# The first batch of a conditioned residual kernel: identity by DMA, transposed h from a product of its own, first weights in halves

**Profile.** How to read it: one execution, slowest core, us unless ns; L and a number is a source line. 1 busy time by engine, 2 the same in 40 slices (tenths; PEclk the granted TensorE clock), 3 DMA queues, 4 the chain that set the end, 5 groups by cost and what they waited for, 6 DMA issues and landing times.

```text
span 311.9 us, 6579 instructions
## 1 busy us (share of the span) xinstructions
PE 296.5 (95%) x2444; PEld 295.3 (95%) x2444; DVE 209.4 (67%) x354; ACT 170.3 (55%) x267; POOL 24.2 (8%) x27
## 2 busy tenths in 40 slices
PE   0799799999999999999999999999999999999995
PEld 0789799999999999999999999999999999999995
DVE  0087983798648882778737984579737886378625
ACT  2169563686248742587337762586435862386521
POOL 0000761000010000100010000100010000100010
PEclk9999999999999999999999999999999999999999
DMA  5958396364153615255162633445052641310001
GB/s 155 275 143 298 106 308 213 93 200 138 50 154 104 201 64 150 68 171 182 34 152 71 198 117 96 106 148 209 19 154 76 202 134 34 101 36 0 2 0 34
DMA packets 47838, 38.95 MB, mean 125 GB/s; under 512 B 17364, under 2 KB 38612, under 8 KB 47828
## 3 DMA queue, kind: packets, MB, share of 16 engines
q1 hardware_dynamic: 47828, 38.81, 41.1%
HBM read 34.87 MB, written 3.93 MB: 124 GB/s over the span
## 4 chain that ended last, share of the span: by engine, by line
PE 90%; issue 4%; DVE 4%; POOL 0%; ACT 0%; POOLq 0%; DVEq 0%; ACTq 0%
PE up_lin L597 28%; PE up_gate L597 28%; PE down L606 28%; PE front L574 3%; PE up_lin L635 2%; DVE wi_split L474 1%; DVE prod_split L481 1%; DVE prod L494 1%; PE down L574 1%; PE down L663 0%; POOL gate_in L334 0%; DVE tT_split L441 0%; DVE x_split L436 0%; ACT gate_row L403 0%; DVE part L540 0%
## 5 line engine op out<-in xcount | busy, mean ns | idle before, releaser
L597 PE MATMUL up_gate<-hT_split,wi_split 128*128 128x256 f32 x768 | 102.7, 283 | 2.0 <-DVE prod L494 1.9
L597 PE MATMUL up_lin<-hT_split,wi_split 128*128 128x256 f32 x768 | 102.7, 283 | 0.0
L597 PEld LDWEIGHTS up_gate<-hT_split,wi_split 128*128 128x128 f32 x768 | 96.7, 192 | 2.4 <-DVE prod L494 2.1
L597 PEld LDWEIGHTS up_lin<-hT_split,wi_split 128*128 128x128 f32 x768 | 96.7, 192 | 0.2 <-DVE wi_split L474 0.2
L606 PE MATMUL down<-wo_split,prod_split 128*128 128x256 f32 x768 | 93.5, 283 | 0.0
L606 PEld LDWEIGHTS down<-wo_split,prod_split 128*128 128x128 f32 x768 | 92.7, 192 | 0.0
L384 ACT ACTIVATE prod<-up_gate 128x512 f32<-128x512 f32 x64 | 38.3, 599 | 54.4 <-PE up_gate L597 45.1
L494 DVE TENSOR_TENSOR prod<-up_lin,prod 128x512 f32<-128x512 f32 x64 | 44.2, 690 | 33.2 <-PE up_lin L597 27.7
L474 DVE TENSOR_TENSOR wi_split<-raw,wi_split 128x1024 fp32r<-128x1024 f32 x36 | 45.7, 1275 | 1.6 <-ACT wi_split L369 1.5
L481 DVE TENSOR_TENSOR prod_split<-prod,prod_split 128x512 fp32r<-128x512 f32 x64 | 46.1, 721 | 0.7
L374 ACT CAST prod_split<-prod 128x512 fp32r<-128x512 f32 x64 | 39.2, 613 | 9.0 <-DVE prod L494 9.0
(11 more groups left out here) (57 smaller groups left out, 122.1 us busy)
## 6 DMA issues: line engine op xcount, KB each, us to landing
raw<-in_L_cond_Wi_dram SPq DMA_DIRECT2D x32, 512.0 KB, 4.5
raw<-in_L_cond_Wo_dram SPq DMA_DIRECT2D x16, 512.0 KB, 4.0
x_sb<-in_x_dram SPq DMA_DIRECT2D x8, 256.0 KB, 2.7
raw<-in_L_cond_sWi_dram SPq DMA_DIRECT2D x4, 512.0 KB, 7.4
out_dram<-out_sb SPq DMA_DIRECT2D x16, 128.0 KB, 1.7
T_blocks<-in_L_cond_T_dram SPq DMA_DIRECT2D x56, 32.0 KB, 2.3
h_spill<-h_blocks SPq DMA_DIRECT2D x28, 64.0 KB, 1.8
hT_blocks<-h_spill SPq DMA_DIRECT2D x7, 256.0 KB, 2.7
```

What stands on the lines that cost most here:

```text
L597: last = nc.tensor.matmul(bank[:, j, :], wi_split[m][:, net, l, c, f * P:(f + 1) * P], hT_split[:, r, c, :], start=i == 0, stop=i == len(t ...
```

**Timings so far.**

- time, median of 3: 313.53 us
- the profiled execution's own span: 311.9 us
- TensorE matmul busy: 296.5 us (95%)
- VectorE busy: 209.4 us (67%)
- ScalarE busy: 170.3 us (55%)
- GpSimd busy: 24.2 us (8%)
- chain that ended last: PE 90%, issue 4%, VectorE 4%

**Computes.**

```python
# x (8, 256, 256); T (100, 256, 256); D_MODEL 256, D_FF 1024, 5 experts; all float32
x = x + einsum('bij,bjk->bik', T[itok_B_1_98 - 1], x)           # h
share_out  = (gelu(h @ sWi0) * (h @ sWi1)) @ sWo                # tanh gelu
expert_out = the same with Wi0, Wi1, Wo [itok_B_0_2] of the batch's label
gate_in = concatenate([expert_out[:, 0], share_out[:, 0]], axis=-1)
w = softmax(relu(gate_in @ g0) @ g1, axis=-1)
out = h + expert_out * w[:, 0] + share_out * w[:, 1]
```

**Patch.** The identity is a constant in DRAM and comes by a DMA issued second; GpSimd no longer makes it, but runs one small partition_all_reduce at its start. T and the identity are summed in PSUM as T is turned (`turn_T0`), so that T + 1 stands for T; transposed h then is a product with x (`hT_product`), and h itself another, without an add. The first two weight pieces are loaded, split and awaited in halves of 256 columns (`quarter`); the low parts of piece 1 are GpSimd's. The expert pieces are split one tile earlier, GpSimd has seven pieces in place of four. g0 is loaded later, turned by TensorE after tile 5, and copied by ScalarE at tile 6 in place of tile 0. The filler matmuls are 5, 3 and none in place of 10, 2 and 2.

```diff
--- before.py
+++ after.py
@@ -1,4 +1,5 @@
 import concourse.bass as bass
+import numpy as np
 from concourse import mybir
 from contextlib import ExitStack
 
@@ -36,17 +37,18 @@
 
 
     PIECES = 6
-    FILL = (10, 2, 2)
+    FILL = (5, 3, 3)
 
 
     BLK = 32
 
     TURN_T, SPLIT_T = {"first": 0, "middle": 2}, {"first": 2, "middle": 4}
     H_TILE = 6
-    POOL_PIECES = ((0, 4), (0, 5), (1, 4), (1, 5))
+    POOL_PIECES = ((0, 3), (1, 1), (0, 4), (0, 5), (1, 3), (1, 4), (1, 5))
     Q = P // BLK
     WI_HALF0, WI_HALF1, WO = (0, 1), (2, 3), (4, 5)
 
+    eye = nc.inline_tensor(np.eye(P, dtype=np.float32), "eye").ap()
     h_spill = nc.dram_tensor("h_spill", (Q, Q, BLK, DC * SC * BLK), FP32, kind="Internal").ap()
 
     with ExitStack() as ctx:
@@ -62,7 +64,8 @@
 
         steps_sb = sb("steps_sb", [1, B], INT32)
         labels_sb = sb("labels_sb", [1, B], INT32)
-        ident = sb("ident", [P, P])
+        ident_split = sb("ident_split", [P, P], FP32R)
+        ident = ident_split[:, :].bitcast(FP32)
         ones = sb("ones", [P, 1])
         act_warm = sb("act_warm", [P, 1])
         g0_sb = sb("g0_sb", [P, 2 * DC, D])
@@ -110,7 +113,7 @@
         spare = ps("spare", [P, SC, D])
 
 
-        turned0, h_rows0, g0T = (front, spare), down, down
+        turned0, hT0, h_rows0, g0T = (front, spare), down, (front, spare), down
 
 
         steps_landed, labels_landed = sem("steps_landed"), sem("labels_landed")
@@ -120,7 +123,10 @@
         hi_done = [sem(f"hi{k}_done") for k in range(PIECES)]
         piece_split = [sem(f"piece{k}_split") for k in range(PIECES)]
         gelu_warm_done, exp_warm_done = sem("gelu_warm_done"), sem("exp_warm_done")
-        ones_made, ident_made, ident_zeroed = sem("ones_made"), sem("ident_made"), sem("ident_zeroed")
+        ones_made, ident_landed, library_loaded = sem("ones_made"), sem("ident_landed"), sem("library_loaded")
+        first_landed = [sem(f"first{m}_landed") for m in range(2)]
+        first_hi_done = [sem(f"first{m}_hi_done") for m in range(2)]
+        first_split = [sem(f"first{m}_split") for m in range(2)]
         tT_ready, x_hi_done, tT_hi_done = sem("tT_ready"), sem("x_hi_done"), sem("tT_hi_done")
         T_blocks_landed, T_turned = sem("T_blocks_landed"), sem("T_turned")
         h_turned, h_spilled, hT_landed = sem("h_turned"), sem("h_spilled"), sem("hT_landed")
@@ -166,13 +172,21 @@
             a = FPH if k in WO else DC
             return raw[k][:, :].rearrange("p (a n) -> p a n", a=a)
 
+        def quarter(ap, q):
+
+            return ap[:, :, q * HALF // 2:(q + 1) * HALF // 2]
+
+        def hT0_rows(kc):
+
+            return hT0[kc][:, 0, :]
+
         def pieces_before(kind, b):
 
 
 
             if kind == "first":
-                return {0: [(0, 2), (0, 3)], 2: [(1, 0)], 3: [(1, 1), (0, 4)], 4: [(1, 2), (0, 5)], 5: [(1, 3)],
-                        6: [(1, 4)], 7: [(1, 5)]}
+                return {0: [(0, 2), (0, 3)], 1: [(1, 0)], 2: [(1, 1), (0, 4)], 3: [(1, 2), (0, 5)], 4: [(1, 3)],
+                        5: [(1, 4)], 6: [(1, 5)]}
             return {t: [(b + 1, k)] for t, k in ((0, 0), (1, 1), (2, 2), (3, 3), (4, 4), (6, 5))}
 
         def is_first(n):
@@ -208,10 +222,14 @@
         @block.sync
         def _(sp):
             sp.dma_start(steps_sb[:, :], itok_t.rearrange("(o b) -> o b", o=1)).then_inc(steps_landed, 16)
+            sp.dma_start(ident, eye).then_inc(ident_landed, 16)
+            sp.dma_start(x_sb[:, :, :], x[0:1, :, :].rearrange("o (c p) d -> p (o c) d", p=P)).then_inc(x_landed, 16)
             sp.dma_start(labels_sb[:, :], itok_e.rearrange("(o b) -> o b", o=1)).then_inc(labels_landed, 16)
 
             def load_x(b):
                 wait(sp, h_done, b)
+                if is_first(b - 1):
+                    sp.wait_ge(x_lo_done, 1)
                 sp.dma_start(x_sb[:, :, :], x[bass.ds(b, 1), :, :].rearrange("o (c p) d -> p (o c) d", p=P)
                              ).then_inc(x_landed, 16)
 
@@ -262,12 +280,17 @@
             def expert_of(b):
                 return sp.value_load(labels_sb[0:1, bass.ds(b, 1)], min_val=0, max_val=N_EXPERTS - 1)
 
-            load_x(0)
+            def load_first(q):
+
+                for m, src in enumerate((sWi0, sWi1)):
+                    sp.dma_start(quarter(raw_view(m), q),
+                                 src[:, q * HALF // 2:(q + 1) * HALF // 2].rearrange("(c p) n -> p c n", p=P)
+                                 ).then_inc((first_landed, raw_landed)[q][m], 16)
+
             sp.wait_ge(steps_landed, 16)
             load_T(0)
-            for k in WI_HALF0:
-                load_piece(0, k)
-            sp.dma_start(g0_sb[:, :, :], g0.rearrange("(c p) n -> p c n", p=P)).then_inc(g0_landed, 16)
+            load_first(0)
+            load_first(1)
             for k in WI_HALF1:
                 load_piece(0, k)
             load_T(1)
@@ -280,6 +303,7 @@
                 load_piece(0, k)
             for k in WI_HALF1:
                 load_piece(1, k, label)
+            sp.dma_start(g0_sb[:, :, :], g0.rearrange("(c p) n -> p c n", p=P)).then_inc(g0_landed, 16)
             sp.dma_start(g1_sb[:, :, :], g1.rearrange("(c p) n -> p c n", p=P)).then_inc(g1_landed, 16)
             for k in WO:
                 load_piece(1, k, label)
@@ -314,12 +338,19 @@
         @block.gpsimd
         def _(pool):
             nc.gpsimd.memset(ones[:, :], 1.0).then_inc(ones_made, 1)
-            nc.gpsimd.memset(ident[:, :], 0.0).then_inc(ident_zeroed, 1)
-            pool.wait_ge(ident_zeroed, 1)
-            nc.gpsimd.affine_select(out=ident[:, :], in_=ident[:, :], compare_op=ALU.not_equal, fill=1.0, base=0,
-                                    pattern=[[-1, P]], channel_multiplier=1).then_inc(ident_made, 1)
-
-
+            pool.wait_ge(ones_made, 1)
+            nc.gpsimd.partition_all_reduce(lmax[:, :], ones[:, :], P, bass.bass_isa.ReduceOp.add
+                                           ).then_inc(library_loaded, 1)
+
+
+            def first_lo(q):
+                pool.wait_ge((first_hi_done, hi_done)[q][1], 1)
+                nc.gpsimd.tensor_tensor(quarter(piece_dst(True, 1, LO), q), quarter(raw_view(1), q),
+                                        quarter(piece_dst(True, 1, HI), q).bitcast(FP32), ALU.subtract
+                                        ).then_inc((first_split, piece_split)[q][1], 1)
+
+            first_lo(0)
+            first_lo(1)
             for n, k in POOL_PIECES:
                 pool.wait_ge(hi_done[k], n + 1)
                 nc.gpsimd.tensor_tensor(piece_dst(is_shared(n), k, LO), raw_view(k),
@@ -390,7 +421,7 @@
                     if t == SPLIT_T.get(kind):
                         x_hi(b + 1)
                         T_hi(b + 1)
-                    if kind == "first" and t == 0:
+                    if kind == "first" and t == H_TILE:
                         for m in range(DC):
                             act.wait_ge(g0T_ready, m + 1)
                             nc.scalar.copy(g0T_sb[:, m, :], g0T[m][:, :, :].rearrange("p a d -> p (a d)")
@@ -414,15 +445,22 @@
             act.wait_ge(ones_made, 1)
             nc.scalar.activation(act_warm[:, :], ones[:, :], ACT.Gelu_apprx_tanh).then_inc(gelu_warm_done, 1)
             act.wait_ge(gelu_warm_done, 1)
+            def first_hi(q, m):
+                act.wait_ge((first_landed, raw_landed)[q][m], 16)
+                nc.scalar.copy(quarter(piece_dst(True, m, HI), q), quarter(raw_view(m), q)
+                               ).then_inc((first_hi_done, hi_done)[q][m], 1)
+
             x_hi(0)
             for r in range(SC):
                 act.wait_ge(of_half(r, tT_ready), 1)
                 nc.scalar.copy(rows0(tT_split, HI, r), turned_rows0(r)).then_inc(of_half(r, tT_hi_done), 1)
-            piece_hi(0, 0)
-            for r in range(SC):
-                act.wait_ge(of_half(r, hT_ready), 1)
-                nc.scalar.copy(rows0(hT_split, HI, r), turned_rows0(r)).then_inc(of_half(r, hT_hi_done), 1)
-            piece_hi(0, 1)
+            first_hi(0, 0)
+            first_hi(0, 1)
+            for kc in range(DC):
+                act.wait_ge(of_half(kc, hT_ready), 1)
+                nc.scalar.copy(hT_split[:, HI, kc, :], hT0_rows(kc)).then_inc(of_half(kc, hT_hi_done), 1)
+            first_hi(1, 0)
+            first_hi(1, 1)
             over_batches(act, batch)
 
 
@@ -552,16 +590,21 @@
                 dve.wait_ge(of_half(r, tT_hi_done), 1)
                 nc.vector.tensor_tensor(rows0(tT_split, LO, r), turned_rows0(r), f32(rows0(tT_split, HI, r)),
                                         ALU.subtract).then_inc(of_half(r, tT_lo_done), 1)
+            def first_lo(q):
+                dve.wait_ge((first_hi_done, hi_done)[q][0], 1)
+                nc.vector.tensor_tensor(quarter(piece_dst(True, 0, LO), q), quarter(raw_view(0), q),
+                                        f32(quarter(piece_dst(True, 0, HI), q)), ALU.subtract
```

(79 more changed lines are left out.)

**Predicted.** The prediction took the kernel to be bound by a serial start, with TensorE nearly gapless from 19.09 us. Its terms, -8 + 3.5 + 1 - 1.5 = -5 us, led to a stated 308.3 us, range 305.3 to 311.3.

**Outcome.** Slower: a run takes 1.7% more time than it did.

The changed kernel took 318.63 us (median of 4 runs, 317.93 to 320.86) against 313.62 us for the kernel before in the same comparison (median of 4). The ratio is 1.0166, with a 95% interval of 1.0124 to 1.0208: it is slower by 5.0 us, where 5.2 us less was forecast. The profiled execution has a span of 317.0 us (before 311.9).

A forecast was written before the change was run, and what follows sets the result against it.

The forecast's parts named there:

- The earlier start: Start of batch 0: identity by DMA, half the filler, transposed h from a product; first tile near 11 us, 8 us saved.
- The landing of the expert weights: Expert weights, issued at about 16 us instead of 18.49, only 2.5 us sooner, land at about 19 to 20 us.
- likeliest case: Expert weights land 3.5 us after issue, at about 19 to 20 us; the forecast 308.3 us goes with it.
- strongest case against: Weights land 6.8 us after issue, ScalarE waits stop tiles, GpSimd's slow splits come last: 8 us lost, 314.5 us; slower 0.05.
- The waits it causes: ScalarE splits expert weights before tile 1's GELU; TensorE waits near tile 3, shortly at tiles 4 to 6: about 3.5 us lost.
- GpSimd's longer list: Three more pieces on GpSimd relieve busy VectorE and spare most of TensorE's 1.98 us idle from 31 to 43 us: 1.5 saved.
- Turning g0 between tiles: Turning g0 between tiles of batch 0 costs 1 us.
- The prediction's own terms: Start -8, waits for expert weights +3.5, turning g0 +1, GpSimd's longer list -1.5: sum -5 us.

**Why the prediction was wrong.**

**The main cause.** The kernel got slower because two things met that apart cost 3 to 4 us each and together 10.7 us, more than the 8.0 us of the earlier start. The expert weights landed much too late for that start, and were awaited on ScalarE ahead of the GELU of tile 1; and GpSimd, with its longer list, ran three splits in one row just when VectorE was clearing what had piled up, so that three of VectorE's subtractions took 2.90, 2.86 and 3.35 us instead of 0.68, 0.69 and 1.22 us. That is 6.5 us more ahead of the multiplication for which TensorE then waited 5.74 us. A table of four kernels with the early start shows it, times in us (the kernel before: 313.62):

| | seven pieces on GpSimd | none on GpSimd |
|---|---|---|
| expert splits one tile earlier (as changed) | 318.63 | 311.03 |
| order of the splits as before | 311.60 | 307.88 |

The early order costs 3.1 us without GpSimd (311.03 - 307.88), GpSimd's pieces cost 3.7 us without the early order (311.60 - 307.88), and both together cost 10.7 us, 3.9 us more than the sum. With the changed order and list kept, but two expert pieces not loaded at all (ScalarE split what lay in the buffers, so that two expert tiles use shared weights), the kernel took 308.60 us: with nothing to await there, the collapse does not come. The 308.60 us may hold some gain from 1 MB less of transfers too.

**The earlier start: right.** The prediction had the first tile of batch 0 near 11 us instead of 19.1, by the identity from DMA, a shorter filler and transposed h from a product. The identity landed by 2.89 us, the product of x started at 7.98 us, the first tile at 11.13 us. 8.0 us were gained there.

**The landing of the expert weights: too early in the forecast.** The forecast of their issue near 16 us was right (16.20 us, held by the T blocks' 6.85 us in the queue). Landing was put at 19 to 20 us; ScalarE got piece (1, 0) at 22.49 us, 6.27 us after its issue in the chain of waits. The profile before had a median of 6.8 us from issue to landing for the eight loads of expert Wi pieces that it issued up to 45 us; the prediction took 3.5 us for its likeliest case, without a reason, and kept the 6.8 for the strongest case against. This is the first step that failed.

**The waits it causes: 3.5 us foreseen, 8.7 us more than before came, and slow products behind them.** TensorE waited 0.57, 4.63 and 5.74 us before tiles 2, 3 and 5, 10.9 us in all. Its products right behind the two long stops ran at a granted clock of 0.50 to 0.53. From the starts in the timeline, tile 3 took 4.3 us and tile 5's two products 4.7 us, where tile 2 behind its short wait took 3.1 us: some 2.8 us more that no term of the sum had. The prediction treated each wait as a delay by itself, not as something that bunches the other engines' work and lets the clock fall.

**GpSimd's longer list: the sign was wrong.** This is the second step that failed. The prediction credited it with 1.5 us, because VectorE was busy 11.28 of 12 us between 31 and 43 us in the kernel before, and fewer pieces would relieve it. Of that busy time 3.8 us was no work, but two stretched subtractions. In the kernel before, with GpSimd at work beside them, one took 2.31 us that takes 0.68 us elsewhere, and one of a whole piece 3.43 us in place of 1.22. TensorE's idle time, which the longer list was to spare, comes right behind them:

```profile
30.69 6.10 POOL L325 TENSOR_TENSOR wo_split<-raw,wo_split 128x1024 fp32r<-128x1024 f32 x2 [21.56 <-ACT wo_split L369]
...
32.20 2.31 DVE L481 TENSOR_TENSOR prod_split<-prod,prod_split 128x512 fp32r<-128x512 f32 x1
...
34.43 3.43 DVE L474 TENSOR_TENSOR wi_split<-raw,wi_split 128x1024 fp32r<-128x1024 f32 x1
...
38.52 1.69 PE L597 MATMUL up_gate<-hT_split,wi_split 128*128 128x256 f32 x12 [1.94 <-DVE prod L494]
```

With only the three added pieces taken off GpSimd again, the changed kernel took 313.96 us: they had cost 4.7 us, not saved 1.5. With no whole piece on GpSimd, VectorE did seven more and the time fell by 7.6 us.
**Turning g0 between tiles: right.** 1 us was foreseen, 0.87 us is in the chain.

**The account.** From the first tile to the down products of batch 0 the kernel before took 27.2 us (19.09 to 46.27) and the changed one 40.2 us (11.13 to 51.36). These 13.0 us more, less the 8.0 us of the start, are the 5.1 us of the spans. Of the 13.0, 10.9 - 2.2 = 8.7 us are longer waits (2.2 are those of the kernel before, 1.94 and 0.25), about 2.8 us the half clock, 0.9 us g0; the rest, about 0.6 us, is not assigned. The prediction's own terms add up to -5.0 us and so to 308.5 us, 0.2 us above the time that it stated. Its strongest case against, 314.5 us, named late weights and slow splits on GpSimd, but only as much as would cancel the gain, and slower had a chance of 0.05.

**What stays open.** Why the runs with only GpSimd's list put back spread over 5.8 us was not found; it would fit with a clock that falls in most of them, as the shortest (310.69 us) had a granted clock of 1.000, the profiled one (313.25 us) 0.995 and the other eight 0.987 to 0.989. In the one profile of each kernel, ScalarE got expert piece (1, 0) at 22.49 us in the changed kernel, and at 21.02 to 21.87 us in the five kernels with order, list or both altered. Whether that difference comes from the edits or from the execution was not tested, and it may hold a part of the 3.9 us. Loading the expert pieces ahead of the T blocks, which would attack the trigger itself, was not tried.

**What to carry to other kernels.**

When a start is moved forward, ask for each transfer that follows whether it moves as far: here TensorE came 8 us sooner and the weights were issued only 2.3 us sooner (16.20 for 18.49 us). Look for a wait for a transfer that stands on an engine ahead of work that the bottleneck needs: putting the expert splits one tile later again gave back 7.0 us here. Before moving elementwise work from VectorE to GpSimd, look whether VectorE's own rows get longer while GpSimd runs; if they do, its busy share is partly waiting, and more work on GpSimd can make it worse.

**What the runs showed of the hardware.**

- The duration that the trace gives for a VectorE instruction can hold its wait for GpSimd: 0.69 us of work appears as 2.90 us, and 1.22 as 3.35, with no idle time shown. In the two kernels without whole pieces on GpSimd no single subtraction in that stretch is longer than 1.23 us.
- GpSimd took 2.39 us for a split of 128x1024 with no subtraction of VectorE's held up beside it, and about 2.8 us in a row beside VectorE's subtractions (5.65 for two); VectorE needs 1.22. The Trainium skill, "GPSIMD Engine Reference", section "3.1 Elementwise — side-by-side cycle accounting", has an addition of two fp32 tensors (2048 elements) 1.96 times slower on GpSimd; for this subtraction of 1024 elements it is 2.39 / 1.22 = 1.96.
- TensorE's granted clock stayed at 1.00 after an idle stretch of 2.73 us (its next twelve products took 1.70 us), and was 0.53 and 0.50 after 4.63 and 5.74 us (2.93 us). With only GpSimd's list put back the wait was 3.07 us, and the clock was 0.73 over the 2.8 us behind it and 0.64 over the 2.6 us after those. With the order of the splits put back the wait was only 2.32 us, and the clock was 0.52 over the 2.8 us behind it (twelve products in 2.86 us). So the length of the idle stretch alone does not tell in these runs whether the clock falls; what else does was not tested.
